# B_gate and B_up loaded in 96 partitions per batch, the rest of every adapter loaded once and copied by GpSimd

## The diff under test

The SP loads of B take only partitions 0 to 95 of each batch (`PAD0` = 96). Partitions 96 to 125 of all 16 adapters are loaded once into `rest`, by six loads on the ScalarE queue, and GpSimd copies them into every batch's place, 32 copies of 32 partitions x 352 elements with a source address from a register. The two indirect gathers of last rows go away. The layout of `bg` is now batch, matrix, elements. The A rows move to other places (three in `act`, five in `spare`, where the first two A_down gathers land later), so two A_down gathers are issued before the copies and two behind them. The loads of x go first on the SP queue; the indices go to the ScalarE queue, four loads instead of eight.

```diff
@@ sync
-    sp.dma_start(keep["adapters"][:, :], ...).then_inc(adapters_full, 16)
-    for j in range(GB):
-        sp.dma_start(ids[RANK * j:RANK * (j + 1), :], ...).then_inc(ids_full, 16)
-    sp.dma_start(rank[:, :], io["rank_of"]).then_inc(ids_full, 16)
     for n in range(NT // XL):
         sp.dma_start(xn[:, XL * n:XL * (n + 1), :], ...).then_inc(x_full[n], 16)
+    sp.dma_start(keep["adapters"][:, :], ...).then_inc(adapters_full, 16)
...
     for n in range(NG):
         numbers = adapter_numbers(sp, keep, n, mybir.EngineType.SP)
         for j in range(GB):
             for g, b in enumerate((io["B_gate"], io["B_up"])):
-                if n == j == 0:
-                    sp.wait_ge(b_zero[g], 1 + g)
-                sp.dma_start(b_of(g, n)[0:FP, j, :],
-                             b[0, bass.ds(numbers[j], 1), 0:W_ROWS_TAIL, :]
+                sp.dma_start(b_of(GB * n + j)[0:PAD0, g, :],
+                             b[0, bass.ds(numbers[j], 1), 0:FC * PAD0, :]
                              .rearrange("a (p j) r -> (a p) (j r)", j=FC)).then_inc(b_full, 16)
-    sp.wait_ge(tail_full, 32)
-    (three loads of the last rows, bg / bgx <- tail)
@@ gpsimd
     nc.gpsimd.memset(wn[PAD0:P, :, :, :], 0.0).then_inc(w_zero, 1)
     pool.wait_ge(w_zero, 1)
+    nc.gpsimd.memset(rest[PAD0:P, :, :, :], 0.0).then_inc(rest_zero, 1)
+    pool.wait_ge(rest_zero, 1)
     pool.wait_ge(rows_done, 1)
     (eight indirect gathers of A_gate and A_up)
-    (memsets of bg and bgx, two indirect gathers of last rows,
-     four memsets and four indirect gathers of A_down)
+    for n in (2, 3):
+        load_ad(n)                       # a memset 128x32, an indirect gather of A_down
+    pool.wait_ge(adapters_full, 16)
+    pool.wait_ge(rest_full, 16 * 6)
+    for g in range(2):
+        pool.wait_ge(a_full[g], 16 * NG)
+    pool.wait_ge(ad_zero, 2)
+    pool.wait_ge(ad_full, 16 * 2)
+    for n in range(NG):
+        numbers = adapter_numbers(pool, keep, n, mybir.EngineType.Pool)
+        for j in range(GB):
+            nc.gpsimd.tensor_copy(b_of(GB * n + j)[PAD0:P, :, :].rearrange("p g x -> p (g x)"),
+                                  rest[PAD0:P, bass.ds(numbers[j], 1), :, :].rearrange("p a g x -> p (a g x)"))\
+                .then_inc(rest_gathered, 1)
+    pool.wait_ge(rest_gathered, B)
+    pool.wait_ge(st_full, NX + NA)
+    for n in (0, 1):
+        load_ad(n)
     pool.wait_ge(b_full, B_LOADS)
@@ scalar
+    for n in range(NG):
+        a.dma_start(ids[:, n:n + 1], ... .to_broadcast([GB, RANK, 1])).then_inc(ids_full, 16)
+    a.dma_start(rank[:, :], io["rank_of"]).then_inc(ids_full, 16)
     a.dma_start(own[:, :], io["own"]).then_inc(own_full, 16)
+    a.wait_ge(rest_zero, 1)
+    for g, b in enumerate((io["B_gate"], io["B_up"])):
+        for first, end in ((PAD0, PAD0 + 16), (PAD0 + 16, FP)):
+            a.dma_start(rest[first:end, :, g, :], b[0, :, FC * first:FC * end, :]
+                        .rearrange("a (p j) r -> p a (j r)", j=FC)).then_inc(rest_full, 16)
+        a.dma_start(rest[FP:FP + 1, :, g, 0:RANK], b[0, :, W_ROWS_TAIL:F, :]
+                    .rearrange("a f r -> f a r")).then_inc(rest_full, 16)
@@ vector
-    nc.vector.memset(bg[PAD0:P, 0:B, :], 0.0).then_inc(b_zero[0], 1)
```

More of the change, by code:

```diff
@@ L76, in ge, with adapter_numbers @@
         eng.wait_ge(sem, value)
-def adapter_numbers(sp, keep, n):
-    return sp.bass.values_load_multi_w_load_instructions(
-        keep["adapters"][0:1, GB * n:GB * (n + 1)], engines=[mybir.EngineType.SP], min_val=0, max_val=R - 1,
+def adapter_numbers(eng, keep, n, kind):
+    return eng.bass.values_load_multi_w_load_instructions(
+        keep["adapters"][0:1, GB * n:GB * (n + 1)], engines=[kind], min_val=0, max_val=R - 1,
         skip_runtime_bounds_check_because="the indices are numbers of adapters")[1]
@@ L94, in ffn_up @@
         xn = act[:, 0:NT * D // T, :].rearrange("p c (i h) -> p (c i) h", h=D)
-        an = act[:, NT * D // T:(NT + 2 * NG) * D // T, :].rearrange("p c (i h) -> p (c i) h", h=D)
+        flat_act = act[:, :, :].rearrange("p c t -> p (c t)")
+        at_an = [flat_act[:, D * (NT + n):D * (NT + n + 1)] for n in range(3)] + [spare[:, D * n:D * (n + 1)] for n in range(5)]
+        rest = flat_act[:, D * (NT + 3):].rearrange("p (a g x) -> p a g x", a=R, g=2)
+        assert R * 2 * FC * RANK == FC * T - D * (NT + 3)
         wn = wn[:, :, :].rearrange("p (i g) h -> p i g h", g=2)
@@ L99, in ffn_up @@
         adn = [spare[:, FPAD * n:FPAD * (n + 1)] for n in range(3)] + [early[:, 0:FPAD]]
-        bgx = early[:, FPAD:2 * FPAD].rearrange("p (b x) -> p b x", b=GB)
+        bgx = early[:, FPAD:2 * FPAD].rearrange("p (b g x) -> p b g x", b=GB // 2, g=2)
         lx = early[:, 2 * FPAD:2 * FPAD + 2 * HALF].rearrange("p (i t) -> p i t", i=2)
@@ L119, in ffn_up @@
         own = sb("own", [P, 2 * GB])
-        row_ids = sb("row_ids", [B, 1], I32)
-        tail_rows = sb("tail_rows", [B, 1], I32)
-        tail = sb("tail", [B, 2, RANK])
         tp = ctx.enter_context(nc.psum_tensor("tp_a", [P, 2, 512], F32))
@@ L128, in ffn_up @@
         id_zero, id_ready = sem("id_zero"), sem("id_ready")
-        w_zero, b_zero = sem("w_zero"), [sem(f"b_zero{g}") for g in range(2)]
+        w_zero, rest_zero = sem("w_zero"), sem("rest_zero")
         XL = 2
@@ L132, in ffn_up @@
         ids_full, adapters_full, own_full = sem("ids_full"), sem("adapters_full"), sem("own_full")
-        rows_done, tails_done, tail_full, ad_zero = sem("rows_done"), sem("tails_done"), sem("tail_full"), sem("ad_zero")
+        rows_done, rest_full, rest_gathered, ad_zero = sem("rows_done"), sem("rest_full"), sem("rest_gathered"), sem("ad_zero")
         a_full, b_full, ad_full = [sem(f"a_full{g}") for g in range(2)], sem("b_full"), sem("ad_full")
@@ L148, in ffn_up @@
         w_rows = [w[0:W_ROWS_TAIL, :].rearrange("(p j) h -> p j h", j=FC) for w in (io["W_gate"], io["W_up"])]
-        B_LOADS = 16 * (2 * B + 3)
+        B_LOADS = 16 * 2 * B
+        BX = B - GB // 2
         half = lambda h: slice(HALF * h, HALF * (h + 1))
@@ L152, in ffn_up, with b_of @@
         W, BG, AD, BU = (0, 1), 2, 3, 4
-        def b_of(g, n):
-            return bgx if (g, n) == (1, NG - 1) else bg[:, B * g + GB * n:B * g + GB * (n + 1), :]
+        def b_of(b):
+            return bg[:, b, :, :] if b < BX else bgx[:, b - BX, :, :]
         with nc.Block() as block:
@@ L159, in _ @@
             def _(sp):
-                with nc.allow_non_contiguous_dma("a few indices and constants"):
-                    sp.dma_start(keep["adapters"][:, :], io["adapter"].rearrange("(o b) -> o b", o=1)).then_inc(adapters_full, 16)
-                    for j in range(GB):
-                        sp.dma_start(ids[RANK * j:RANK * (j + 1), :], io["adapter"].rearrange("(n j) -> j n", j=GB)[j]
-                                     .partition_broadcast(RANK)).then_inc(ids_full, 16)
-                    sp.dma_start(rank[:, :], io["rank_of"]).then_inc(ids_full, 16)
                 for n in range(NT // XL):
@@ L168, in _ @@
                                  .rearrange("(t p) h -> p t h", p=P)).then_inc(x_full[n], 16)
+                with nc.allow_non_contiguous_dma("the numbers of the adapters"):
+                    sp.dma_start(keep["adapters"][:, :], io["adapter"].rearrange("(o b) -> o b", o=1)).then_inc(adapters_full, 16)
                 sp.wait_ge(w_zero, 1)
@@ L182, in _ @@
                 for n in range(NG):
-                    numbers = adapter_numbers(sp, keep, n)
+                    numbers = adapter_numbers(sp, keep, n, mybir.EngineType.SP)
                     for j in range(GB):
                         for g, b in enumerate((io["B_gate"], io["B_up"])):
-                            if n == j == 0:
-                                sp.wait_ge(b_zero[g], 1 + g)
-                            sp.dma_start(b_of(g, n)[0:FP, j, :],
-                                         b[0, bass.ds(numbers[j], 1), 0:W_ROWS_TAIL, :]
+                            sp.dma_start(b_of(GB * n + j)[0:PAD0, g, :],
+                                         b[0, bass.ds(numbers[j], 1), 0:FC * PAD0, :]
                                          .rearrange("a (p j) r -> (a p) (j r)", j=FC)).then_inc(b_full, 16)
-                sp.wait_ge(tail_full, 32)
[L192 to L195, removed]
                 for c in range(2, FC):
@@ L223, in _, with load_ad @@
                     for n in range(NG):
-                        pool.indirect_dma_start(out=an[:, NG * g + n, :], out_offset=None, in_=a[0].rearrange("a r h -> (a r) h"),
+                        pool.indirect_dma_start(out=at_an[NG * g + n], out_offset=None, in_=a[0].rearrange("a r h -> (a r) h"),
                                                 in_offset=bass.IndirectOffsetOnAxis(ap=rows[:, n:n + 1], axis=0))\
                             .then_inc(a_full[g], 16)
[L227 to L236, removed]
+                def load_ad(n):
                     nc.gpsimd.memset(adn[n][:, F:FPAD], 0.0).then_inc(ad_zero, 1)
```

(28 more changed lines are left out.)

## The computation

```python
def lora_add(base, inp, A, B):          # A: (16, 16, in), B: (16, out, 16)
    Ab, Bb = A[adapter], B[adapter]
    t = einsum('bri,bni->bnr', Ab, inp)
    return base + einsum('bor,bnr->bno', Bb, t) * 0.5
gate = lora_add(x @ W_gate.T, x, A_gate, B_gate)      # 512 -> 1376
up   = lora_add(x @ W_up.T,   x, A_up,   B_up)
x    = x + lora_add((silu(gate) * up) @ W_down.T, silu(gate) * up, A_down, B_down)
x    = x + attention(x)                               # 32 query heads, 8 key heads, paged cache
```

## Where the time went without the edit

| | |
|---|---|
| median of 3 runs | 1575.87 us (1575.56 to 1576.69) |
| the profiled execution | 1575.15 us, span 1573.4 us |
| TensorE busy | 1483.4 us, 94% of the span |
| VectorE, ScalarE, GpSimd busy | 899.8, 720.7, 471.8 us |
| mean granted clock of TensorE | 0.973 |

### Profiler output for the unedited kernel

How to read it: one execution, slowest core, us unless ns; L and a number is a source line. 1 busy time by engine, 2 the same in 40 slices (tenths; PEclk the granted TensorE clock), 3 DMA queues, 4 the chain that set the end, 5 groups by cost and what they waited for, 6 DMA issues and landing times. The chain is left out here.

```text
span 1573.4 us, 27359 instructions
## 1 busy us (share of the span) xinstructions
PE 1483.4 (94%) x8888; PEld 1280.8 (81%) x8888; DVE 899.8 (57%) x2353; ACT 720.7 (46%) x1853; POOL 471.8 (30%) x867
## 2 busy tenths in 40 slices
PE   6079999898999999999899999999999999999999
PEld 6068888544888888887799999999999999978887
DVE  5022222432566666763688888888888888743333
ACT  3011111101344444873566666666666666642332
POOL 5010000000233333321655555555555555200000
PEclk9589999999999999999899999999999999999999
DMA  6311103101556656566655555555555555573431
GB/s 218 113 43 34 33 27 98 32 27 49 164 170 185 191 158 207 168 214 216 196 193 187 192 192 190 190 190 191 188 188 189 189 190 201 211 262 118 143 107 54
DMA packets 170962, 240.20 MB, mean 153 GB/s; under 512 B 18775, under 2 KB 113047, under 8 KB 169688
## 3 DMA queue, kind: packets, MB, share of 16 engines
q1 hardware_dynamic: 150936, 166.63, 33.3%
q0 software_dynamic: 19712, 72.04, 13.4%
q10 hardware_dynamic: 192, 0.01, 0.0%
HBM read 179.90 MB, written 58.72 MB: 152 GB/s over the span
## 5 line engine op out<-in xcount | busy, mean ns | idle before, releaser
L1424 PE MATMUL pS<-kg,qb 128*128 128x288 f32 (+1 forms) x1024 | 280.8, 397 | 7.4 <-PEq L772 4.7
L1317 ACT ACTIVATE pr<-pr,nmax 128x544 f32<-128x544 f32 x256 | 191.7, 749 | 208.8 <-DVE nmax L1374 208.8
L1447 PEld LDWEIGHTS pO<-pT,vg 128*128 128x128 f32 x2048 | 268.6, 192 | 13.3 <-ACT pT L1326 0.3
L1447 PE MATMUL pO<-pT,vg 128*128 128x128 f32 x2048 | 269.9, 275 | 0.2 <-ACT oo L1334 0.2
L1374 DVE CUSTOM_DVE_ANT_0 pr<-pS,mask,rstd_b 128x544 f32<-128x544 f32 x256 | 200.7, 784 | 73.7 <-PE pS L1424 69.6
L1143 POOL COPY kg<-kc 128x256 f32 x512 | 190.3, 424 | 120.4 <-PE pS L1424 86.7
L1424 PEld LDWEIGHTS pS<-kg,qb 128*128 128x128 f32 x1024 | 176.0, 192 | 37.8 <-issue 5.4
L1053 POOL TENSOR_TENSOR rr<-kg 128x512 f32<-128x512 f32 x80 | 103.6, 1295 | 198.7 <-DVE kg L1009 198.7
L1433 PE MATMUL pP<-ident,pr 128*128 128x128 f32 x1024 | 160.6, 279 | 0.3 <-DVE pTn L1395 0.3
L1125 PE MATMUL pp<-wTh_q,xh 128*128 (+1 forms) x384 | 158.4, 413 | 1.4 <-DVE wTl_q L951 1.4
L1127 PE MATMUL pp<-wTh_q,xl 128*128 (+1 forms) x384 | 151.2, 394 | 0.0
(11 more groups left out here) (194 smaller groups left out, 2607.0 us busy)
## 6 DMA issues: line engine op xcount, KB each, us to landing
q_s<-qvo SPq DMA_DIRECT2D x64, 256.0 KB, 2.3
qb<-q_s SPq DMA_DIRECT2D x64, 256.0 KB, 4.1
o_s<-oo SPq DMA_DIRECT2D x32, 512.0 KB, 5.2
vn<-v_s SPq DMA_DIRECT2D x192, 64.0 KB, 2.8
on<-in_L_cond_Wo_dram SPq DMA_DIRECT2D x16, 512.0 KB, 4.7
wo_s<-wo SPq DMA_DIRECT2D x16, 512.0 KB, 3.6
kn<-in_L_cond_k_cache_dram SPq DMA_DIRECT2D x16, 512.0 KB, 4.3
v_s<-qvo SPq DMA_DIRECT2D x16, 512.0 KB, 3.1
```

The lines of the kernel that those rows point to most:

```text
L1317: nc.scalar.activation(pr[:, k % 4, 0:NKEY], pr[:, k % 4, 0:NKEY], ACT.Exp, bias=nmax[:, i:i + 1], scale=-1.0, accum_out=total[:, i:i + 1] ...
L1424: mm = nc.tensor.matmul(pS_keys[:, keys], qb[h // HH][:, h % HH, :], kg[m % 2][:, first_page:end_page, h, :], start=True, stop=True)
L1447: nc.tensor.matmul(out, vg[m % 2][:, c, HD * h:HD * (h + 1)], pT[:, i, P * c:P * (c + 1)], start=(c == 0), stop=False)
```

## On the chip

Change in run time: -1.3%.

The changed kernel takes 1555.37 us (1553.07 to 1557.54, 4 runs) against 1575.92 us before (1575.56 to 1576.69, 4 runs): ratio 0.987, 95% interval 0.9858 to 0.9883, or 20.5 us saved.

A forecast was written before the change was run, and what follows sets the result against it. The prediction took TensorE's wait for B as the limit, ended after the change by GpSimd's last A_down gather near 62 us instead of about 88. Of 26 us, 25 were gained: 1575.9 - 25 = 1551 us, range 1541 to 1562.

The forecast's parts named there:

- What binds: TensorE's one 48.2 us stop before the first turn of B: B loads spread over few DMA engines, not limited by bytes.
- When B is there: SP's B loads: start near 6 us, 0.45 us each, B there near 40 us, or near 50 at 114 GB/s.
- the six issues on ScalarE: ScalarE's added issues at the start: may cost a few microseconds with the moved A phase, but hide in TensorE's wait.
- GpSimd ends last: Before the first turn of B: GpSimd's stage copy done near 58 us, its last A_down gather landing near 62 us.
- The copies: GpSimd's 32 copies after the gathers: 0.65 us each plus four rounds of register loads, 24 us, ending near 54 us.
- The strongest way to a slower kernel: GpSimd's register-address copies cost 2.4 us each, end near 110 us; kernel about 1600 us; chance of slower 0.04.
- The moved A phase hides in the wait: Start of the kernel: moving the A phase may cost a few microseconds, but these hide in TensorE's wait for B.
- The total: Whole kernel: TensorE 26 us earlier, all but about 1 us gained, 1575.9 - 25 = 1551 us.

## Afterwards

### Why the prediction held, and which of its steps did not

The main cause of the gain is how a load is dealt to the DMA engines. Before, each of the 64 loads of B had 125 partitions, the DMA share stood at 0.35 with 114 GB/s, a load took 0.79 us, and TensorE stood still for 48.2 us until all of B was there. With 112 partitions instead of 125 and nothing else changed the kernel took 1550.9 us against 1575.5; with 115 partitions it took 1570.8 against 1575.9. The three partitions between 115 and 112 are 3% of the bytes and 19.5 us. A load of 125 or 115 partitions comes with five small packets, one of 112 or 96 with sixteen, which fits five engines and sixteen. With 112 or 96 partitions a load leaves SP every 0.49 us, and the issue is the limit.

The first turn of B adds up from three steps: 112 partitions bring it from 86.7 to 63.2 us; 96 partitions and loads that no longer wait for memsets bring it to 59.3 us; what else the change adds takes it back to 66.6 us.

- **What binds: right.** I said that the loads were spread over few engines and not limited by bytes, and that TensorE's one long stop was the place. The two counts above show the first; the stop fell from 48.2 to 18.0 us, and between the first turn of B and the end the spans differ by 1.9 us. Two readings behind it were off: the 63 loads from 23.9 us on left every 0.91 us on average, not 0.88, and what GpSimd waited for at the very end was the load of the last rows (output 1375), there 5.8 us after the last of the 64 had left SP. The change removes it, which saves about 2 us: the stage copy began 3.8 us after the last B load left SP in the run with 112 partitions, which keeps it, and 1.9 us after in the changed kernel without its copies.
- **When B is there: wrong, and the step that failed.** I said that the loads would start near 6 us and B would be there near 40 us, or 50 at the old rate (6 and 38 us make 44). They started at 11.5 us, behind the six W loads, which kept the SP queue until 9.6 us (the kernel before had sent one B load by 23.9 us), and the last landed at 65.8. The pace of 0.49 us held only from about 40 us on; the first 32 loads took about 1 us each. The sum had no term for the other loads on the same DMA engines. The largest of these that was tried is the change's own: with the six loads of the remaining partitions left out, and the copies still made, the last B load left SP at 50.0 instead of 60.2 us and the kernel took 1547.4 us, 8 us less. I had put the six issues on ScalarE down as hidden in the wait; they were not. Between 10 and 15 us ScalarE's queue took 58.8% of the DMA engines' time for 0.38 MB. The Trainium skill, "DMA: Bandwidth & Descriptors", section "Issuing engines are not separate DMA queues", says that transfers from all queues run on the same 16 engines and interleave. The trace agrees: SP's queue moved 0.31 MB in that window with these loads there and 0.80 MB without them.
- **GpSimd ends last: wrong in this kernel.** It waited another 7.3 us for B after its own work. Only without the six loads does GpSimd come last: there the stage copies began at 56.3 us and the last A_down gather was there at 61.8, close to the 58 and 62 us of my sum.
- **The copies: two terms missed, one for the other.** I had them from 30 to 54 us, 24 us long. They ran from 40.5 to 56.0, 15.6 us long (0.49 us each, where I had put 0.65 us and the register loads). The strongest way to a slower kernel, 2.4 us each, is thereby gone. They are still not free: with them left out the first turn of B came 4.4 us earlier, most likely because they push two gathers of A_down from 44 to 57 us, where the last B loads are under way.
- **The moved A phase hides in the wait: right, as far as one run shows.** The indices were ready at 18.2 us instead of 8.1, and TensorE's other work ahead of B ended 10 us later. With the indices loaded first again the rows were ready at 8 us, the first turn of B came 1.8 us later, and the kernel took 1557.0 us: no gain to be had there.
- **The total: near, and in part by luck.** 1551 us was forecast, 1555.4 measured, in the range of 1541 to 1562. The sum took 25 us off, from TensorE's turns 26 us earlier; they came 20.1 us earlier, and the kernel 20.5. The last wait was ended by the B loads, which I had put 16 to 26 us too early, and not by GpSimd, which I had last; that the two end within 4 us of each other (65.8 us measured, 62 in the sum) is luck.

What stays open: why six loads of 1050 packets delay the last B load by 10.2 us, when the packets' own time is about 70 us of one engine or 4.4 us of all sixteen (5.5 points of share over 80 us). That they do is shown. One explanation fits the SP queues of the two kernels: early issue slots that are lost cannot be made good later, since from 40 us on the issue is the limit; the lag against the kernel without them was 5.1 us at the ninth load, 15.2 at the 25th, 10.2 at the 41st, and stayed within 0.1 of that to the last. Another part may be that the A gathers began 3.3 us later beside the six loads. Neither was tested by itself, and neither was an earlier start of the loads with 125 partitions.

### What to carry to other kernels

When a window shows a DMA share that stands at a fixed fraction while an engine waits for the loads, look at the outermost size of the loads (here the number of partitions) before looking at the bytes: 112 instead of 125 were worth 24.6 us, and 115 only 5.1. Rows cut off to reach such a count have to come from somewhere, and that transfer runs on the same DMA engines; here it gave back 8 of the 28.5 us that the change brings without it. Before moving work to an idle engine ask what is issued behind it in program order: the first turn of B came 4.4 us earlier without the copies, although they were done 9.8 us before the last B load landed, and the two gathers that they delay are the likely reason.

### What was not expected of the hardware

- Tiny loads on another queue wait long behind large ones. The indices and `rank`, issued on ScalarE's queue by 5.8 us beside 2 MB of x and the first W loads on SP, were there at 18.0 us; the same values issued ahead of x on SP were there at 7.7 us. Without the six loads of the remaining partitions, which follow them on ScalarE's queue, they were there at 14.7 us.
- Spreading a load makes its bytes dearer, though the load is faster. With 96 partitions (40 to 50 us of the run without the six loads) 133 GB/s take a share of 0.50; with 125, before, 114 GB/s take 0.35. For each engine's worth of share that is 16.6 against 20.4 GB/s for the same 704-byte rows. Part of it is the small packets, sixteen a load instead of five: the mean packet is 606 bytes (1.33 MB in 2193) against 677 (4.53 MB in 6696), 10% less, where the rate is 19% less. The rest is open.
- A GpSimd copy of 32 partitions whose source address comes from a register costs 0.49 us for 352 elements, as much as one with a fixed address (0.50 us for 384 elements in 128 partitions).
